# Casting an adjacency matrix in 104 pieces over two attention layers, and mixing three steps behind the scores

## The edit

- A DMA casts 32 rows of the adjacency instead of 128, four times in each pair of row tiles (steps 0, 2, 4 and 6), in both layers: 104 pieces. Before, 26 pieces were cast, all in layer 2.
- `probs_t` has three buffers, `sums` and `factor` four, and TensorE mixes step w-3 instead of w-2 between the scores of step w. Exponentials wait for the accumulation of w-4 instead of w-2. The ring of `halves` keeps three buffers.
- The making of finished rows, their stores and the sign products come one step later. To fit into SBUF, the first input goes into `x_rows` and the product rows lie in `work`; two loads move to other steps.

```diff
...
-        sems["probs_ready"] = [[sem(f"probs_ready{b}{u}") for u in (0, 1)] for b in (0, 1)]
+        sems["probs_ready"] = [[sem(f"probs_ready{b}{u}") for u in (0, 1)] for b in range(LAG)]
+CAST_ROWS = 32
+CAST_STEPS = (0, 2, 4, 6)
+LAG = 3
...
-        return 16 * ((first_window + w) // 2 + 1)
+        return 16 * ((first_window + w) // LAG + 1)
+
+    def turned_slot(w):
+        return (first_window + w) % LAG
+
+    def sum_slot(w):
+        return (first_window + w) % (LAG + 1)
...
-        probs_t = sb("probs_t", [P, 2, 2, 8, P], F16)
+        probs_t = sb("probs_t", [P, LAG, 2, 8, P], F16)
...
-        squares = sb("squares", [P, D], F32)
-        first_rows = squares
...
-        factor = sb("factor", [P, 2, 2], F32)
-        sums = sb("sums", [P, 2, 2], F32)
+        factor = sb("factor", [P, LAG + 1, 2], F32)
+        sums = sb("sums", [P, LAG + 1, 2], F32)
...
-            product_rows = sb("product_rows", [P, D], F16)
+            product_rows = work[:].rearrange("p u d -> p (u d)").bitcast(F16).rearrange("p (u d) -> p u d", u=2)[:, :, 0:D]
...
                 def turn_probs(w, u):
                     sp.wait_ge(probs_split, through(w, u))
-                    if w >= 2:
-                        sp.wait_ge(mixed, through(w - 2, u))
-                    sp.dma_start_transpose(probs_t[:, slot(w), u, 0:2 * key_tiles(w)],
+                    if w >= LAG:
+                        sp.wait_ge(mixed, through(w - LAG, u))
+                    sp.dma_start_transpose(probs_t[:, turned_slot(w), u, 0:2 * key_tiles(w)],
...
                 def load_first(i, u):
                     t = 2 * i + u
-                    into = first_rows[:] if u == 0 else x_rows[:, 0]
-                    if u == 1:
-                        sp.wait_ge(x_used, used(i, 1))
-                    elif i >= 1:
-                        sp.wait_ge(x_used, used(i - 1, 3))
-                    sp.dma_start(into, x_first[t * P:(t + 1) * P, :]).then_inc(first_loaded[u], 16)
+                    sp.wait_ge(x_used, used(i, u + 1))
+                    sp.dma_start(x_rows[:, u], x_first[t * P:(t + 1) * P, :]).then_inc(first_loaded[u], 16)
...
-                    if step == 5 and i < J:
-                        load_x(i)
+                    if 1 <= i <= J and step == 0:
+                        load_x(i - 1)
...
-                        for t, at in late_tiles(w, 3, 5):
+                        for t, at in late_tiles(w, 4, 6):
                             store(t)
                             turn_bits(t)
-                        for t, at in late_tiles(w, 5, 7):
+                        for t, at in late_tiles(w, 6, 8):
                             store_products(t)
...
-                    mix(w - 2, 0, 0)
+                    mix(w - LAG, 0, 0)
...
-                    mix(w - 2, 0, 1)
+                    mix(w - LAG, 0, 1)
...
-                    mix(w - 2, 1, 0)
-                    mix(w - 2, 1, 1)
+                    mix(w - LAG, 1, 0)
+                    mix(w - LAG, 1, 1)
...
                 def exps(w):
                     act.wait_ge(shift_ready, first_window + w + 1)
-                    if w >= 2:
-                        act.wait_ge(accumulated, through(w - 2, 1))
+                    if w >= LAG + 1:
+                        act.wait_ge(accumulated, through(w - LAG - 1, 1))
...
-                    if last_layer and w % 3 == 2 and casts < T:
-                        pool.dma_start(adj_t16[casts * P:(casts + 1) * P, :],
-                                       adj_t[casts * P:(casts + 1) * P, :]).then_inc(adj_cast, 16)
-                        casts += 1
+                    if step_of(w) in CAST_STEPS:
+                        n = (first_pair + pair_of(w)) * len(CAST_STEPS) + CAST_STEPS.index(step_of(w))
+                        pool.dma_start(adj_t16[n * CAST_ROWS:(n + 1) * CAST_ROWS, :],
+                                       adj_t[n * CAST_ROWS:(n + 1) * CAST_ROWS, :]).then_inc(adj_cast, 16)
...
-                    if i >= 1 and step == 2 and i <= J:
+                    if i >= 1 and step == 3 and i <= J:
                         add_rows(i - 1)
-                    for t, u in late_tiles(w, 3, 5) if last_layer else late_tiles(w, 2, 3):
+                    for t, u in late_tiles(w, 4, 6) if last_layer else late_tiles(w, 3, 4):
                         make_y(t // 2, u)
...
-                    if 0 <= w - 2 < windows:
-                        add_total(w - 2)
-                        accumulate(w - 2, 0)
+                    if 0 <= w - LAG < windows:
+                        add_total(w - LAG)
+                        accumulate(w - LAG, 0)
```

More of the change, by code:

```diff
@@ L134, in build @@
             "adj_checked", "pad_zeroed", "weight_loaded", "negative_made", "signs_made", "signs_turned",
-            "above", "bits_turned", "sign_products", "products_kept", "products_stored", "adj_cast")}
+            "above", "bits_turned", "sign_products", "products_kept", "products_stored")}
         sems.update({name: [sem(f"{name}{r}") for r in range(count)] for name, count in (
             ("x_loaded", 4), ("x_turned", 4), ("keys_turned", 2), ("adj_loaded", 3), ("row_loaded", 2), ("first_loaded", 2), ("stored", 2),
-            ("project_chain", LAYERS), ("attend_chain", LAYERS))})
+            ("project_chain", LAYERS), ("attend_chain", LAYERS), ("adj_cast", LAYERS))})
         sems["q_ready"] = [[sem(f"q_ready{b}{n}") for n in range(3)] for b in (0, 1)]
-        sems["probs_ready"] = [[sem(f"probs_ready{b}{u}") for u in (0, 1)] for b in (0, 1)]
+        sems["probs_ready"] = [[sem(f"probs_ready{b}{u}") for u in (0, 1)] for b in range(LAG)]
         x_mid = nc.dram_tensor("x_mid", [NP, D], F32, kind="Internal").ap()
@@ L529, in attend @@
             sems[n] for n in ("weight_loaded", "negative_made", "signs_made", "signs_turned"))
-        above, bits_turned, sign_products, products_kept, products_stored, adj_cast = (
-            sems[n] for n in ("above", "bits_turned", "sign_products", "products_kept", "products_stored", "adj_cast"))
+        above, bits_turned, sign_products, products_kept, products_stored = (
+            sems[n] for n in ("above", "bits_turned", "sign_products", "products_kept", "products_stored"))
+    adj_cast = sems["adj_cast"][layer]
     J = T // 2
@@ L584, in landed_probs @@
     def landed_probs(w):
-        return 16 * ((first_window + w) // 2 + 1)
+        return 16 * ((first_window + w) // LAG + 1)
[3 more added lines that the diff above has]
+        return (first_window + w) % (LAG + 1)
     def probs_sem(w, u):
-        return probs_ready[(first_window + w) % 2][u]
+        return probs_ready[turned_slot(w)][u]
     uses = 4 if last_layer else 2
@@ L624, in attend @@
             bits_t = sb("bits_t", [P, DC, P], F16)
-            product_rows = sb("product_rows", [P, D], F16)
             weight_rows = q_t[:, (first_pair + 1) % 2].rearrange("p a q -> p (a q)").bitcast(F32)
             negative = acc[:].rearrange("p u d -> p (u d)").bitcast(F16)
+            product_rows = work[:].rearrange("p u d -> p (u d)").bitcast(F16).rearrange("p (u d) -> p u d", u=2)[:, :, 0:D]
             sign_rows = work[:].rearrange("p u d -> p (u d)").bitcast(F16)
+        else:
+            squares = sb("squares", [P, D], F32)
         p_scores = ps("p_scores", [P, 2, 3, BANK], F32)
@@ L709, in store_products @@
                     sp.wait_ge(products_kept, t + 1)
-                    sp.dma_start(products_out[t * P:(t + 1) * P, :], product_rows[:]).then_inc(products_stored, 16)
+                    sp.dma_start(products_out[t * P:(t + 1) * P, :], product_rows[:, t % 2]).then_inc(products_stored, 16)
                 turn_queries(0)
@@ L734, in _ @@
                         turn_queries(i + 1)
-                    if step == 5 and i < J:
-                        load_x(i)
+                    if 1 <= i <= J and step == 0:
+                        load_x(i - 1)
                     if last_layer:
-                        if step == 6 and i < J:
-                            load_first(i, 0)
-                        if i >= 1 and step == 2:
+                        if 1 <= i <= J and step == 3:
+                            load_first(i - 1, 0)
                             load_first(i - 1, 1)
-                        for t, at in late_tiles(w, 3, 5):
+                        for t, at in late_tiles(w, 4, 6):
                             store(t)
                             turn_bits(t)
-                        for t, at in late_tiles(w, 5, 7):
+                        for t, at in late_tiles(w, 6, 8):
                             store_products(t)
                     else:
-                        for t, at in late_tiles(w, 2, 3):
+                        for t, at in late_tiles(w, 3, 4):
                             store(t)
@@ L784, in mix @@
                         for n, (ph, vh) in enumerate(passes):
-                            last = pe.matmul(p_out[:, u], probs_t[:, slot(w), u, ph * tiles + j, :],
```

(47 more changed lines are left out.)

## What the kernel has to compute

```python
def _gat_layer(x, W, adj):
    proj = x @ W
    Wh, Ws = jnp.split(proj, 2, axis=-1)
    scores = Wh @ Ws.T
    a = jax.nn.softmax(scores, axis=-1) * adj
    out = a @ Wh
    out = out + x
    return jax.nn.leaky_relu(out, NEG_SLOPE)
...
# _L1_gnn_ref(x, support, weight)
    bw = _bin_sign(weight)
    ba = _bin_sign_z(x)
    xw = ba @ bw.T
    out = support @ xw
    return jax.nn.relu(out)
...
x = _layernorm(x + _L0_gnn_ref(x, adj, L0_gnn_W_stack), axis=-1)   # two _gat_layer
x = _layernorm(x + _L1_gnn_ref(x, adj, L1_gnn_weight), axis=-1)
```

## Baseline

| | value |
|---|---|
| median of 3 runs | 2454.01 us (2451.74 to 2456.82) |
| the profiled execution | 2466.29 us, span 2464.5 us, mean granted TensorE clock 0.957 |
| TensorE matmuls (PE) busy | 2175.1 us (88% of the span) |
| VectorE (DVE) busy | 1527.5 us (62%) |
| ScalarE (ACT) busy | 914.9 us (37%) |
| GpSimd (POOL) busy | 677.1 us (27%) |
| hardware DMA queue q1 | 340.77 MB, 61.3% of the 16 engines' span |
| software DMA queue q0 (the casts) | 22.15 MB, 5.1% |
| PE, line 785 (mix) | 981.3 us busy, 88.1 us idle before it, 87.9 of that for the turned probabilities |
| PE, line 761 (scores) | 826.8 us busy, 65.1 us idle before it |

### One profiled run, no edit

The page is one execution under the profiler, slowest core; times in us unless marked ns, Lnnn a source line. Parts: engine busy times, 40 slices in busy tenths (PEclk is TensorE's granted clock), DMA queues, the critical chain, the costliest instruction groups (busy, mean ns, idle before and its releaser), DMA issues. The chain is left out here.

```text
span 2464.5 us, 38703 instructions
## 1 busy us (share of the span) xinstructions
PE 2175.1 (88%) x13260; PEld 1304.2 (53%) x13260; DVE 1527.5 (62%) x3933; ACT 914.9 (37%) x2071; POOL 677.1 (27%) x599
## 2 busy tenths in 40 slices
PE   3987999999999999949968899889888998899599
PEld 1434666666666666614335555555555555565244
DVE  3664777777777777755644656556565565567255
ACT  5663434344333434325642334333333333333000
POOL 1872222222222222206742222222222222222000
PEclk9998999999999999969989999999999999999799
DMA  5886655566666666537877778677767777665675
GB/s 171 173 178 147 131 133 126 132 133 146 134 141 141 138 137 140 121 121 180 186 172 149 154 148 167 137 162 162 155 136 159 165 145 163 133 152 127 224 245 185
DMA packets 733231, 378.97 MB, mean 154 GB/s; under 512 B 640816, under 2 KB 654128, under 8 KB 732208
## 3 DMA queue, kind: packets, MB, share of 16 engines
q1 hardware_dynamic: 724304, 340.77, 61.3%
q0 software_dynamic: 1248, 22.15, 5.1%
q10 hardware_dynamic: 7488, 13.63, 1.7%
HBM read 204.60 MB, written 59.64 MB: 107 GB/s over the span
## 5 line engine op out<-in xcount | busy, mean ns | idle before, releaser
L785 PE MATMUL p_out_a<-values,probs_t_a 128*128 128x512 f16 x4056 | 981.3, 385 | 88.1 <-DMA probs_t_a<-halves_a 87.9
L761 PE MATMUL p_scores_a<-keys_t,q_t_a 128*128 128x256 f16 x6552 | 826.8, 277 | 65.1 <-DMA q_t_a<-values 33.5
L917 POOL TENSOR_TENSOR row_a<-row_a,adj_rows_a 128x512 f32<-128x512 f32 (+1 forms) x364 | 447.6, 1247 | 1417.2 <-ACT row_a L871 1358.4
L761 PEld LDWEIGHTS p_scores_a<-keys_t,q_t_a 128*128 128x128 f16 x6552 | 646.5, 99 | 273.4 <-DMA q_t_a<-values 34.5
L785 PEld LDWEIGHTS p_out_a<-values,probs_t_a 128*128 128x128 f16 x4056 | 398.5, 99 | 481.2 <-issue 119.4
L863 ACT ACTIVATE row_a<-p_scores_a 128x256 f32<-128x256 f32 x468 | 179.1, 383 | 933.9 <-PE p_scores_a L761 933.4
L977 DVE SCALAR_TENSOR_TENSOR halves_a<-row_a,halves_a 128x512 f16<-128x512 f32 (+1 forms) x364 | 260.4, 715 | 284.4 <-ACT halves_a L884 283.3
L500 PE MATMUL p_rows_p<-w_p,x_t_p 128*128 128x512 f16 x1248 | 280.7, 386 | 89.0 <-DMA x_t_p<-x_p 88.7
L996 DVE SCALAR_TENSOR_TENSOR acc_a<-acc_a,factor_a,p_out_a 128x512 f32<-128x512 f32 x312 | 232.8, 746 | 195.4 <-PE p_out_a L785 190.0
L871 ACT ACTIVATE row_a<-row_a,shift_a,scales 128x512 f32<-128x512 f32 (+1 forms) x364 | 280.6, 773 | 132.0 <-DVE shift_a L967 132.0
L932 DVE CUSTOM_DVE_ANT_0 row_a<-row_a,p_scores_a 128x256 f32<-128x256 f32 x468 | 196.0, 419 | 121.9 <-PE p_scores_a L761 117.0
(11 more groups left out here) (102 smaller groups left out, 1286.1 us busy)
## 6 DMA issues: line engine op xcount, KB each, us to landing
adj_rows_a<-adj_rows SPq DMA_DIRECT2D x312, 256.0 KB, 3.2
adj_t<-adj_blocks POOLq DMA_DIRECT2D x26, 832.0 KB, 7.8
adj_b<-adj_t SPq DMA_DIRECT2D x26, 832.0 KB, 4.5
s_rows<-sum_rows_p SPq DMA_DIRECT2D x26, 512.0 KB, 2.9
x_rows_a<-x_rows SPq DMA_DIRECT2D x39, 256.0 KB, 3.5
values<-x_rows SPq DMA_DIRECT2D x13, 512.0 KB, 5.4
adj_rows_a<-adj_rows SPq DMA_DIRECT2D x52, 128.0 KB, 3.0
x_mid<-work_a SPq DMA_DIRECT2D x26, 256.0 KB, 3.4
```

Source lines behind the costliest of these rows:

```text
L761: last = pe.matmul(bank(w, name), queries(pair_of(w), q_block, qh, c), keys_t[:, kh, k_block, c, cols], start=(first and c == 0 and n == 0 ...
L785: last = pe.matmul(p_out[:, u], probs_t[:, slot(w), u, ph * tiles + j, :], values[:, 4 * step_of(w) + j, vh, :], start=(j == 0 and n == 0) ...
L917: pool.tensor_tensor(piece, piece, adj_rows[:, n % ADJ_RING, 0:width(w)], ALU.mult).then_inc(masked, 1)
```

## Measured

The kernel now needs 3.4% less time.

| | before | after |
|---|---|---|
| median | 2454.9 us (2451.74 to 2456.82) | 2370.28 us (2369.71 to 2371.99) |
| ratio, 95% interval | | 0.9658 (0.9641 to 0.9674) |
| profiled execution, span | 2464.5 us | 2368.7 us |
| mean granted TensorE clock | 0.957 | 0.969 |

The kernel became 84.6 us faster, outside the stated range of 2382 to 2432 us on its fast side.

A forecast was written before the change was run, and what follows sets the result against it. The prediction took TensorE to set the pace in both attention stages. A credit of 65 us for removed waits, less 5 and 4 for score reads and 6 for fill, gave 50 us saved: 2404 us, range 2382 to 2432.

The forecast's parts named there:

- Where the time would go: Layer 2's mixes: TensorE's 78.5 us of waits for turned probabilities, blamed on casts sharing DMA engines with transposes, would nearly vanish.
- What removes the waits: Layer 2: halved cast traffic, pieces a quarter as large, and one more step, 9.3 us, against waits up to 4.6 us.
- The size of the removed wait: Layer 2's TensorE waits for turned probabilities: 65 us credited out of 78.5 us.
- The next wait behind: TensorE's waits for VectorE's score reads would take back 5 us in layer 2 and 4 us in layer 1.
- The fill: A third step without a mix at each layer's start, drained at its end: 3 us a layer, minus 6.
- The way to the other side: Late transposes delay ScalarE's exponentials through three halves; layer 2 keeps waits, layer 1 gains some 20 us: 2470 us; slower 0.07.
- The sum: Both layers: 65 us credited, less 5, 4 and 6, leaves a gain of 50 us.

## Afterwards

### Why the prediction was right in its direction and too small

**The main cause.** Casts of 832 KB, 26 of them, held up the DMA transposes of the probabilities in layer 2. TensorE waited 81.8 us for them there, in 32 places, and after at least 15 of these ran for a few us at a lower clock, down to the 1.2 GHz level. The change removes the waits twice over: shorter casts delay the transposes less, and a step more of lag hides what delay is left. From its first scores to its last mix, layer 2 became 95.1 us shorter between the two traces. It lost 81.8 us of waits for turned probabilities, 29.9 of matmul busy time and 9.1 before the sign products, and got 31.6 us of waits for VectorE's score reads; some 5 us are in gaps not named.

**Where the time would go: right.** The prediction put the gain into layer 2's waits for turned probabilities and named the casts as what disturbs the transposes. After the change TensorE waits 0 us for them. In the kernel before, a wait of TensorE followed each of the 26 casts, 75.5 us in all, and a transpose issued right behind a cast held its queue for up to 6.26 us instead of 1.24. Layer 2's mixes start at 1289.3 us and not, as the prediction says, at 1329.7: the view that it read began at 1330.

**What removes the waits: only half right.** It leaned on the lag, 9.3 us of slack against waits of up to 4.6 us, and named the size of the casts in passing. The lag with the casts of before gave 2404.8 us (ratio 0.9776); the short casts with the old lag gave 2387.4 us (0.9691); both gave 2370.3 us (0.9658). The parts overlap: by the ratios 55 and 76 us each alone, 84 together. The 55 carry the cost of a load that came to be late with the lag: with this load issued earlier, the lag with the casts of before gave 2369.7 us, 81 us. By layers the parts differ. With the short casts alone layer 2 took 902.2 us, less than the 911.5 with both, but layer 1 took 890.9 instead of 864.7, for short casts run there too and TensorE waited 25.8 us for turned probabilities; the lag removes these waits. What helps in the casts is the short piece and not the thinner traffic: with the same bytes in each pair in one piece of 128 rows instead of four of 32, the old lag waited 143.3 us for turned probabilities instead of 38.4, and the kernel took 2530 us. Those long pieces all stood in a crowded step. In layer 2 they were followed by waits of 4.2 us each, the same as the four casts of the kernel before that fell on this step amid twice the traffic, against 2.9 us for all 26 of before. The step thus explains a part, and thinness took nothing off.

**The size of the removed wait: too small.** 65 us were credited, out of 78.5 in the stretch that was read; the whole stage had 81.8 and all of it went. 17 us missed. Layer 1's 6.1 us of the same waits, named but credited nothing, went too. For the sign products the prediction credited nothing. Their wait for turned bits did stay (12.1 us before, 12.7 after), but gaps of 9.7 us before them, which no other engine ended, fell to 1.5. They stayed at 9.8 with the short casts alone and were 1.5 with the lag alone, so they belong to the lag; what they are stays open.

**The clock: the term that was missing.** The sum counted idle time alone. The rows that it read had a sign of the rest: the longest mixing matmul took 634 ns in layer 2 and 379 in layer 1. Mixing matmuls of layer 2 averaged 392 ns before and average 381 after, and the granted clock of its mixing stretch went from 0.96 to 0.99. This is worth 29.9 us of busy time in the stage. That idleness is the cause was tested, in one run, in layer 1 of the changed kernel, which ran at the upper clock: with 93.6 us of stalls of TensorE put in and nothing else changed, its clock fell to 0.95, its matmuls took 41.1 us more and the layer 128.5 us more. So a microsecond of such waits cost about 1.4 us there (93.6 + 41.1, over 93.6), and in layer 2 before the same reading gives (81.8 + 29.9) / 81.8, also 1.4. The price holds for waits of that length, 3.7 us on average in the test. With the short casts and the old lag, layer 2 had 12.6 us of waits of at most 2.2 us, and its mixing matmuls averaged 379 ns at a granted clock of 1.00; in its layer 1, with 25.8 us of waits of up to 3.1 us, the clock read 0.99. The Trainium skill, "TensorE: Matmul & The Clock Gate", section "Part 1: The HAM clock gate", has recent activity of the array set the clock to one of two levels; the 0.50 behind the stalls agrees.

**The next wait behind: wrong in size and in source.** The prediction charged 5 us in layer 2 and 4 us in layer 1 for VectorE's score reads. Layer 1 got 1 us; layer 2 got 31.6 us, from a detail of the diff that the prediction did not weigh. With its own buffer gone, the first input's tile (the rows that are added to the result of layer 2) is loaded at the end of step 3 and needed at the head of step 4, and VectorE waits for it 12 times, 43.0 us in all; its splits and the second score read behind them are late. With this one load issued ahead of the turns of the same step, TensorE's waits for score reads in layer 2 fall from 37.6 to 8.5 us and the kernel takes 2331.65 us, 38.6 us less.

**The fill: charged 6 us, came to about 3, and hidden.** A third step without a mix was to cost 3 us at each layer's start. Layer 1 starts its mixes 10 us later and ends them at 1063.7 us instead of 1063.9. TensorE's waits for ScalarE's copies, which lie mostly in these first steps, rose from 4.0 to 7.7 us in layer 1 and fell from 6.7 to 5.7 in layer 2. Layer 1 ends no later because its 6.1 us of waits for turned probabilities went. Its waits for score reads rose from 14.9 to 15.9 us.

**The way to the other side: it didn't happen.** Late transposes were to hold up ScalarE through the ring of three halves. With the lag and the long casts, ScalarE had no wait for a DMA in layer 2; what came back were late adjacency loads (GpSimd waited 63.0 us for them) and the late load of the first input.

**The sum.** What failed is the price of the waits and not their place: the step after them, a slower clock, stood at nothing. The sum of 50 us was 34.6 us short of the medians' difference and 45.8 us short of that of the two profiled executions, from which the terms come. Too little was put down for the removed waits (17 us in layer 2, 6 in layer 1), nothing for the clock (30) and for the gaps before the sign products (9), and about 3 too much for the fill; against that, some 24 us too little were charged for the next wait. These terms make 41 of the 45.8 us; the rest is in gaps not named.

### What to carry to other kernels

A bulk DMA that nobody waits for can still be the dearest thing in a stage, if small transfers that an engine waits for share its DMA engines: cut it into short pieces, which here brought 76 us without a buffer, and look at how long the issue of the small transfers takes beside it. Price a TensorE wait with the clock that it costs as well, by the mean matmul time and granted clock of the same stretch; waits of some 4 us cost it here, scattered ones of under 2.3 us in layer 2 did not. When buffers are merged to make room for a deeper pipeline, follow each moved load from its issue to its first use; here one late load ate 39 of 123 possible microseconds (84.6 gained, 38.6 more with the load earlier).

### What the runs showed of the hardware

- A DMA transpose issued just behind a cast of 832 KB occupied the SyncE queue for 6.26 us instead of 1.24, and in the kernel with one such cast in step 2 of every pair the longest took 13.6 us. With casts of 208 KB the longest was 4.2 us with the old lag, 3.5 in the changed kernel and 4.3 with its load moved.
- After a stall of 3.66 us the granted clock was at 0.50; 25 stalls of at most 4.5 us, 93.6 us in all, cost 41.1 us of matmul time beside themselves.
- With 18 waits of at most 2.2 us, 12.6 us in all, the granted clock of layer 2 read 1.00.
